# Softmax sums inverted on 128x16 tiles after a trip through memory, in both attentions of a decoder layer

## The diff under test

In both attentions VectorE now copies the 128x512 tile of sums out of PSUM. The sync engine's queue writes one row for each head and half to DRAM, reads the sums back as 128x16 values, VectorE inverts these, and the queue writes them to DRAM and reads them back repeated over the partitions (32 or 64 each). Before, self-attention had only the write of the rows and the repeated read, and cross-attention had no trip. The last unit of each attention still inverts the whole tile. In self-attention the product of the output with the reciprocals comes one block later (`j == 5`, not 4), and the load of the mask is issued ahead of the trip. In cross-attention the product comes ten blocks later (`j == 13`, not 3); the store of the output and the load of the keys, queries and values for the iteration after next follow it in the same queue.

```diff
@@ self_attention, sync
     sp.wait_ge(s_dst, 64 * (u + 1))
+    if not inverted:
+        sp.dma_start(few_sums[:], few(sum1_dram, p, b)).then_inc(s_few, 16)
+        sp.wait_ge(s_inv, u + 1)
+        sp.dma_start(few(rsum1_dram, p, b), few_inverse[:]).then_inc(s_ist, 16)
+        sp.wait_ge(s_ist, 16 * u + 16)
...
     u = 2 * p
+    load_mask(u + 1, 0)
     spread(u, p, 0)
-    load_mask(u + 1, 0)
     store(u, p, 0)
...
-    spread(u + 1, p, 1)
     if not last:
         load_mask(u + 2, 0)
+    spread(u + 1, p, 1, inverted=last)
     store(u + 1, p, 1)
@@ self_attention, vector
-    dve.reciprocal(rden_sb[:], m_ps[0][:]).then_inc(s_dsb, 1)
+    if last:
+        dve.reciprocal(den_sb[:], m_ps[0][:]).then_inc(s_dsb, 1)
+    else:
+        dve.tensor_copy(den_sb[:], m_ps[0][:]).then_inc(s_dsb, 1)
+
+def invert(u):
+    dve.wait_ge(s_few, 16 * u + 16)
+    dve.reciprocal(few_inverse[:], few_sums[:]).then_inc(s_inv, 1)
...
-    if j == 4 and not f0:
+    if j == 3 and not f0:
+        invert(u - 1)
+    if j == 5 and not f0:
         quotient(u - 1)
@@ cross_attention, sync
+def spread(it, f):
+    c = NH * it + f
+    sp.wait_ge(s_dsb, c + 3)
+    for h in range(4):
+        sp.dma_start(sum2_dram[it, f, h:h + 1, :], den_sb[f][32 * h:32 * h + 1, :]).then_inc(s_dst, 16)
+    sp.wait_ge(s_dst, 64 * c + 64)
+    sp.dma_start(few_sums[f][:], few(sum2_dram, it, f)).then_inc(s_few, 16)
+    sp.wait_ge(s_inv, c + 1)
+    sp.dma_start(few(rsum2_dram, it, f), few_inverse[f][:]).then_inc(s_ist, 16)
+    sp.wait_ge(s_ist, 16 * c + 16)
+    for h in range(4):
+        sp.dma_start(r_bc[f][32 * h:32 * h + 32, :], rsum2_dram[it, f, h:h + 1, :].to_broadcast([32, HALF]))\
+            .then_inc(s_rb, 16)
...
+    spread(it, 0)
     store(it, 0)
+    if not (last and par == 1):
+        spread(it, 1)
     store(it, 1)
     if not last:
         load(it + 2, par)
@@ cross_attention, vector
 def collect_sums(it, f):
     dve.wait_ge(s_den, NH * it + f + 1)
-    dve.reciprocal(den_sb[f][:], den_ps[:]).then_inc(s_dsb, 1)
+    dve.tensor_copy(den_sb[f][:], den_ps[:]).then_inc(s_dsb, 1)
+
+def invert(it, f):
+    dve.wait_ge(s_few, 16 * (NH * it + f) + 16)
+    dve.reciprocal(few_inverse[f][:], few_sums[f][:]).then_inc(s_inv, 1)
+
+def quotient(it, f):
+    dve.wait_ge(s_rb, 64 * (NH * it + f) + 64)
     dve.wait_ge(s_osb, NH * it + f + 3)
-    dve.wait_ge(s_dsb, NH * it + f + 3)
-    dve.tensor_tensor(o_sb[f][:], o_sb[f][:], den_sb[f][:], ALU.mult).then_inc(s_quot, 1)
+    dve.tensor_tensor(o_sb[f][:], o_sb[f][:], r_bc[f][:], ALU.mult).then_inc(s_quot, 1)
+
+def finish(it, f, j):
+    if j == 3:
+        collect_sums(it, f)
+    if j == 8:
+        invert(it, f)
+    if j == 13:
+        quotient(it, f)
```

More of the change, by code:

```diff
@@ L80, in decoder_layer @@
         attnT_dram = scratch("attnT_dram", (B, PAIRS, P, N))
+        sum1_dram = scratch("sum1_dram", (B, PAIRS, 2, N))
         rsum1_dram = scratch("rsum1_dram", (B, PAIRS, 2, N))
+        sum2_dram = scratch("sum2_dram", (B * GROUPS, NH, 4, HALF))
+        rsum2_dram = scratch("rsum2_dram", (B * GROUPS, NH, 4, HALF))
         x1_dram = scratch("x1_dram", (B, N, D))
@@ L110, in self_sem @@
             return self_sems[-1]
-        self_attention(nc, self_sem, x, wqkv, qk_scale, mask, mask_min, attnT_dram, rsum1_dram, ident, ones, ones_block, s_const,
+        self_attention(nc, self_sem, x, wqkv, qk_scale, mask, mask_min, attnT_dram, (sum1_dram, rsum1_dram), ident, ones, ones_block, s_const,
                        scratch, flags, flag[0], load_first)
@@ L135, in decoder_layer @@
         s_ffn = sem("ffn_loads")
-        cross_attention(nc, sem, q2_dram, k2_dram, v2_dram, attn2T_dram, ones,
+        cross_attention(nc, sem, q2_dram, k2_dram, v2_dram, attn2T_dram, sum2_dram, rsum2_dram, ones,
                         (norm2_q, norm2_k, mask_min, flags), (win, bin_, w1, b1, w2, b2, wout, bout), ffn_tiles, s_ffn)
@@ L152, in decoder_layer, with self_attention @@
         feed_forward(nc, sem, attn2T_dram, xwo, x1_dram, ident, ones, ffn_tiles, s_ffn, out)
-def self_attention(nc, sem, x, wqkv, qk_scale, mask, mask_min, attnT_dram, rsum1_dram, ident, ones, ones_block, s_const,
+def self_attention(nc, sem, x, wqkv, qk_scale, mask, mask_min, attnT_dram, sum_drams, ident, ones, ones_block, s_const,
                    scratch, flags, flag, load_first):
@@ L159, in sbo @@
             return outer.enter_context(nc.sbuf_tensor(name, shape, dt))
+        sum1_dram, rsum1_dram = sum_drams
         xnT_hi = sbo("xnT_hi", [P, DC, T], F32R)
@@ L323, in self_attention @@
             o_sb = sb("o_sb", [P, N])
-            rden_sb = sb("rden_sb", [P, HALF])
+            den_sb = sb("den_sb", [P, HALF])
+            few_sums, few_inverse = (sb(k, [P, 2 * N // P]) for k in ("few_sums", "few_inverse"))
             r_bc = sb("r_bc", [P, N])
@@ L352, in self_attention @@
             s_rb, s_quot = sem("a_rb"), sem("a_quot")
+            s_few, s_inv, s_ist = sem("a_few"), sem("a_inv"), sem("a_ist")
             s_mask, s_min = sem("a_mask"), sem("a_min")
@@ L359, in _, with few, spread @@
             def _(sp):
-                def spread(u, p, b):
+                def few(dram, p, b):
+                    return dram[b, p].rearrange("h t -> (h t)").rearrange("(q v) -> q v", q=P)
+                def spread(u, p, b, inverted=False):
                     sp.wait_ge(s_dsb, u + 1)
@@ L365, in spread @@
                             r = 32 * (2 * f + h)
-                            sp.dma_start(rsum1_dram[b, p, h:h + 1, f * HALF:(f + 1) * HALF],
-                                         rden_sb[r:r + 1, :]).then_inc(s_dst, 16)
+                            sp.dma_start((rsum1_dram if inverted else sum1_dram)[b, p, h:h + 1, f * HALF:(f + 1) * HALF],
+                                         den_sb[r:r + 1, :]).then_inc(s_dst, 16)
                     sp.wait_ge(s_dst, 64 * (u + 1))
+                    if not inverted:
[3 more added lines that the diff above has]
+                        sp.wait_ge(s_ist, 16 * u + 16)
                     if not (isinstance(u, int) and u == 0):
@@ L673, in add, with collect_sums @@
                             dve.tensor_tensor(acc[:], acc[:], probs[j % 2][f][:], ALU.add).then_inc(s_acc, 1)
-                def invert_sums(u, first=False):
+                def collect_sums(u, first=False, last=False):
                     dve.wait_ge(s_den, u + 1)
@@ L722, in body @@
                             squares(u + 2, 0)
-                        invert_sums(u, f0)
+                        collect_sums(u, f0, not nxt)
                 squares(0, 0, first=True)
@@ L1262, in _, with cross_attention @@
                                 pe.matmul(ps[g][:], ones_block[:], k_sq[:, g % 2, :], start=True, stop=True).then_inc(s_norm, 1)
-def cross_attention(nc, sem, q2_dram, k2_dram, v2_dram, attn2T_dram, ones,
+def cross_attention(nc, sem, q2_dram, k2_dram, v2_dram, attn2T_dram, sum2_dram, rsum2_dram, ones,
                     flag_data, ffn_drams, ffn_tiles, s_ffn):
@@ L1280, in cross_attention @@
         den_sb = [sb(f"d_den{f}", [P, HALF]) for f in range(NH)]
+        few_sums, few_inverse = ([sb(f"d_few{k}{f}", [P, 4 * HALF // P]) for f in range(NH)] for k in ("s", "i"))
+        r_bc = [sb(f"d_rbc{f}", [P, HALF]) for f in range(NH)]
         NS = 3
@@ L1291, in cross_attention @@
         s_osb, s_dsb, s_quot = sem("d_osb"), sem("d_dsb"), sem("d_quot")
+        s_dst, s_few, s_inv, s_ist, s_rb = sem("d_dst"), sem("d_few"), sem("d_inv"), sem("d_ist"), sem("d_rb")
         s_b2z = sem("d_b2z")
@@ L1325, in load, with few @@
                 sp.dma_start(v_sb[par][:], v2_dram[it]).then_inc(s_v[par], 16)
+            def few(dram, it, f):
+                return dram[it, f].rearrange("h t -> (h t)").rearrange("(q v) -> q v", q=P)
+            def spread(it, f):
[11 more added lines that the diff above has]
+                        .then_inc(s_rb, 16)
             def store(it, f):
@@ L1503, in body @@
                         add(i, par, 0, j)
-                        if j == 3 and not (first and par == 0):
-                            collect_sums(it - 1, 1)
+                        if not (first and par == 0):
+                            finish(it - 1, 1, j)
                     collect(it, 0)
@@ L1508, in body @@
                         add(i, par, 1, j)
-                        if j == 3:
-                            collect_sums(it, 0)
+                        finish(it, 0, j)
                     collect(it, 1)
@@ L1515, in _ @@
                 body(i, False)
-            collect_sums(ITS - 1, 1)
+            dve.wait_ge(s_den, NH * ITS)
+            dve.reciprocal(r_bc[1][:], den_ps[:]).then_inc(s_dsb, 1)
+            dve.wait_ge(s_osb, NH * ITS + 2)
+            dve.wait_ge(s_dsb, NH * ITS + 2)
+            dve.tensor_tensor(o_sb[1][:], o_sb[1][:], r_bc[1][:], ALU.mult).then_inc(s_quot, 1)
             dve.wait_ge(s_flag, 1)
```

## The computation

```python
def _softmax(x, axis=-1):
    return jax.nn.softmax(x, axis=axis)
# self-attention: b, n = 2, 1024; 16 heads of 64
    q = _l2norm(q) * q_scale
    k = _l2norm(k) * k_scale
    attn = jnp.einsum('bhid,bhjd->bhij', q, k) * DH ** (-0.5)
    attn = jax.nn.softmax(attn, axis=-1)
    out = jnp.einsum('bhij,bhjd->bhid', attn, v)
...
# cross-attention: 1024 queries, 2048 keys; 16 heads of 32
    attn = jnp.einsum('bhqd,bhkd->bhqk', qh / temperature, kh)
    attn = jnp.where(mask[:, None, :, :] == 0, NEG, attn)
    attn = jax.nn.softmax(attn, axis=-1)
    out = jnp.einsum('bhqk,bhkd->bhqd', attn, vh)
...
    x = x + self_attention(layernorm(x))
    x = x + cross_attention(layernorm(x), ctx)
    x = x + ffn(layernorm(x))
```

## The kernel as it stood

| what | us |
|---|---|
| median of 3 runs (lowest, highest) | 1999.77 (1992.76, 2004.16) |
| the profiled execution: its own time, its span | 1986.58, 1984.8 |
| busy in the span: TensorE (PE), VectorE (DVE), ScalarE (ACT) | 1774.6 (89%), 1360.0 (69%), 1087.9 (55%) |
| start of the first and last self-attention reciprocal | 132.0, 844.5 |
| start of the first and last cross-attention reciprocal | 1311.0, 1846.2 |

### One profiled run, no edit

One profiled execution on the slowest core, in us unless ns is written; L12 is line 12 of the kernel. 1 busy time (PEld: TensorE's weight loads), 2 busy tenths in 40 slices (PEclk: granted clock), 3 DMA queues, 4 the chain that ended last, 5 costly groups with the idle time before them and its releaser, 6 DMA issues. The chain is left out here.

```text
span 1984.8 us, 34358 instructions
## 1 busy us (share of the span) xinstructions
PE 1774.6 (89%) x13008; PEld 1066.5 (54%) x13008; DVE 1360.0 (69%) x1364; ACT 1087.9 (55%) x1365; POOL 145.4 (7%) x102
## 2 busy tenths in 40 slices
PE   4799999999999999949996998699999999999586
PEld 4666666666666666437775777233333333333364
DVE  6366666666666666733333554599999999999585
ACT  2355555555555555523333222588888888888233
POOL 1111111111111111000000120000000000000000
PEclk8899999999999999969998999799999999999797
DMA  3001111111111111335557352502202202200411
GB/s 128 11 22 59 43 59 42 58 42 58 42 58 42 58 42 59 107 138 192 185 185 237 99 199 75 218 7 93 96 7 97 93 7 96 92 9 10 137 62 64
DMA packets 89586, 165.24 MB, mean 83 GB/s; under 512 B 9648, under 2 KB 42928, under 8 KB 86384
## 3 DMA queue, kind: packets, MB, share of 16 engines
q1 hardware_dynamic: 89456, 163.50, 24.3%
HBM read 108.82 MB, written 54.66 MB: 82 GB/s over the span
## 5 line engine op out<-in xcount | busy, mean ns | idle before, releaser
L1460 ACT ACTIVATE d_p<-d_sc 128x1024 f32<-128x1024 f32 x512 | 497.2, 1023 | 95.2 <-PE d_sc L1374 91.5
L1485 DVE TENSOR_TENSOR d_acc<-d_acc,d_p 128x2048 f32<-128x2048 f32 x192 | 440.0, 2292 | 14.2 <-ACT d_p L1460 5.4
L578 ACT ACTIVATE probs<-sc_ps 128x1024 f32<-128x1024 f32 x256 | 248.6, 1022 | 108.7 <-PE sc_ps L480 89.1
L1387 PE MATMUL d_ops<-d_p,d_v 128*32 128x512 f32 x2048 | 273.6, 606 | 12.1 <-DVE d_o L1490 12.1
L491 PE MATMUL o_ps<-probs,qkv 128*64 128x512 f32 x1024 | 247.7, 605 | 0.0
L673 DVE TENSOR_TENSOR pacc<-pacc,probs 128x1024 f32<-128x1024 f32 x192 | 225.9, 1220 | 14.6 <-ACT probs L578 14.6
L453 PE MATMUL m_ps<-w_hi,xnT_hi 128*128 128x384 f32 x512 | 180.3, 352 | 20.9 <-DVE klo L658 8.5
L561 ACT ACTIVATE sq<-m_ps 128x256 f32<-128x256 f32 x128 | 49.3, 385 | 236.3 <-PE m_ps L455 236.3
L454 PE MATMUL m_ps<-w_lo,xnT_hi 128*128 128x384 f32 x512 | 173.9, 340 | 0.0
L455 PE MATMUL m_ps<-w_hi,xnT_lo 128*128 128x384 f32 x512 | 173.8, 340 | 0.0
L637 DVE TENSOR_REDUCE ss<-sq 128x8 f32<-128x512 f32 x64 | 43.8, 685 | 171.3 <-ACT qkv L562 171.3
(11 more groups left out here) (184 smaller groups left out, 2704.9 us busy)
## 6 DMA issues: line engine op xcount, KB each, us to landing
mask_sb<-mask SPq DMA_DIRECT2D x32, 512.0 KB, 4.6
r_bc<-rsum_dram SPq DMA_DIRECT2D x32, 256.0 KB, 3.9
attnT_dram<-o_sb SPq DMA_DIRECT2D x16, 512.0 KB, 3.1
k_dram<-c_khi SPq DMA_DIRECT2D x32, 256.0 KB, 2.8
k_dram<-c_klo SPq DMA_DIRECT2D x32, 256.0 KB, 3.0
v_dram<-c_v SPq DMA_DIRECT2D x32, 256.0 KB, 2.9
boraw<-attnT_dram SPq DMA_DIRECT2D x8, 1024.0 KB, 8.5
d_khi<-k_dram SPq DMA_DIRECT2D x8, 1024.0 KB, 5.6
```

Source lines behind the costliest of these rows:

```text
L578: act.activation(probs[j % 2][f][:], sc_ps[f][:], ACT.Exp, scale=DH ** -0.5).then_inc(s_pr, 1)
L1387: last = pe.matmul(o_ps[32 * h:32 * h + 32, :], v_sb[par][:, j, 32 * h:32 * h + 32], probs[s % NP][:, h * HALF:(h + 1) * HALF], start=(j = ...
L1460: act.activation(probs[s % NP][:, pair * 2 * HALF:(pair + 1) * 2 * HALF], sc_ps[group(par, s, pair) % NS][:], ACT.Exp, scale=DK ** -0.5).t ...
L1485: dve.tensor_tensor(acc[f][:], acc[f][:], probs[s % NP][:], ALU.add).then_inc(s_acc, 1)
```

## Expected

The prediction took VectorE to bound cross-attention, with TensorE close behind, and TensorE to bound self-attention. It summed 21 us saved in cross-attention and about 6 us in self-attention to 27 us less, 1973 us, range 1953 to 1998 us.

## On the chip

Change in run time: -1.1%.

The changed kernel took 1976.88 us (median of 4 runs, 1963.71 to 1980.54), the kernel before on the same chip 1998.84 us (4 runs): a ratio of 0.9886, with a 95% interval from 0.9848 to 0.9923. That is 22 us less. The profiled execution of the changed kernel took 1974.62 us, with a span of 1972.8 us.

A forecast was written before the change was run, and what follows sets the result against it.

The forecast's parts named there:

- VectorE bound cross-attention before: Cross-attention: VectorE, busy 507.7 of 535.2 us (33.8 a half), was the limit, with TensorE close behind at 500.5 us.
- The new cost: Cross-attention, each half: a copy like the 0.69 us one and a 128x16 reciprocal of some 0.2 us replace a 3.36 us reciprocal.
- the path from VectorE to TensorE: Cross-attention: VectorE's late additions keep buffers of probabilities from ScalarE, and so scores from TensorE; no size given.
- so TensorE's 33.4 us becomes the limit and at most 2.3 us a half can be had: Cross-attention: with VectorE at 31.4 us plus about 1 us of waiting, TensorE limits; at most 34 us in all.
- the loads were taken to hold up the trip: Cross-attention: sums queue perhaps 8 us behind some 22 us of loads; the small reciprocal may wait microseconds in every second half.
- 21 us were forecast: Cross-attention: 1.4 us saved a half, 21 us in all, less than the ceiling because of the loads.
- The sum for the other side: Cross-attention: 8 stalls of some 6 us, less the savings, give about 2010 us; slower had chance 0.09.
- I forecast 6 us: Self-attention, bound by TensorE: of its 8.0 us wait for the reciprocal to free its PSUM tile, about 6 us come back.

## Afterwards

### Why the prediction was right in direction, near in size partly by luck, and wrong about the path and the limit

The measured gain was 22 us (1998.84 to 1976.88 us), the forecast 27, and the time fell into the range.

**The main cause.** In cross-attention VectorE no longer came late to the handover between two halves. TensorE may not write the next half's output into its single PSUM tile before VectorE has copied the last one out; before, its matmuls waited 12.1 us for that copy, in 11 places, and after the change not at all. From the trace of the kernel before, in cross-attention's window, TensorE's waits and then ScalarE's (total, times, longest in us):

```profile
PE d_sc L1374 <- ACT d_p L1460: 18.5, 65, 1.7
PE d_ops L1387 <- DVE d_o L1490: 12.1, 11, 1.7
...
ACT d_p L1460 <- PE d_sc L1374: 69.6, 219, 1.9
ACT d_p L1460 <- DVE d_acc L1485: 3.3, 14, 0.2
```

With the cross-attention part alone the stretch from the first to the last inversion of its sums fell from 535.2 to 521.2 us and the kernel from 1996.23 to 1972.83. With nothing but a copy in place of the reciprocal, and no trip through memory, the stretch was 523.1 us with that wait gone too. So it is the 2.4 to 2.7 us of VectorE's time in each half that did it, not the route of the reciprocals.

**Right: VectorE bound cross-attention before.** Its work of 33.8 us a half and its wait of 1.1 us for the sums made 34.9 of 35.7 us (34.3 and 1.0 of 35.8 in a regular half, of the length that most halves share), and taking work off it shortened the stretch. The new cost was sized right as well: the copy took 0.69 us, the 128x16 reciprocal 0.245 (0.2 forecast).

**Wrong: the path from VectorE to TensorE.** The prediction had VectorE's late additions keep buffers of probabilities from ScalarE, and so scores from TensorE. ScalarE waited for those additions 3.3 us in all, never longer than 0.2. What VectorE's lateness cost went straight to TensorE, at the copy of the output tile, and the prediction doesn't name that wait.

**Wrong: "so TensorE's 33.4 us becomes the limit and at most 2.3 us a half can be had".** What took over was the ring of ScalarE and TensorE, 2.18 us a block: one exponential of a first pair of heads, the twelve score matmuls that its PSUM slot allows, and the next exponential. It makes 34.9 us a half. It was there before the change too: between two handovers the exponentials of a block began 2.18 us after those of the last (1602.49, 1604.66, 1606.84), and only the handover added to that. A regular half went from 35.8 to 34.8 us, so about 1 us a half could be had, some 15 us and not 34; the stretch gave 11.0 with the whole change and 14.0 with its cross-attention part alone. With 64 columns taken off the first exponential of each block the stretch fell by another 12.7 us, from 524.2 to 511.5; with the same columns taken off the second it fell by 0.9. TensorE's busy time had said 93.5% before; of the 34.7 us left, 18.5 were waits for ScalarE inside the ring, which VectorE's relief hardly touched (17.1 after). The rows that showed it were there to be asked for: ScalarE waited 69.6 us for scores in 219 places of that window.

**Mis-sized: the loads were taken to hold up the trip.** I counted 22 us for the loads of an iteration, by 5.6 us for 1 MB one after the other, and a stall of some microseconds in every second half. The five loads, 4 MB, are all issued within 3 us, and the last lands 11.6 us after its own issue: 13.8 us for all, so the landing time of one megabyte was no price per megabyte. The trip behind them began as they ended. VectorE did not wait for the trip once, and the stretch without it was only some 1 us shorter, once a single wait of 3.4 or 3.5 us of TensorE, of unknown cause, is taken from both. The Trainium skill, "DMA: Bandwidth & Descriptors" (Anatomy of one DMA), puts a fixed cost of about 2 us on a transfer and lets only the rest grow with the bytes. The trace agrees in kind, on another path than the page's: the small reads of 8 KB landed after 1.6 us.

**Luck in the size.** Two errors met, a ceiling too high by some 20 us and a loss in the trip that wasn't there, so 21 us were forecast where the stretch gave 11 to 14. The sum for the other side, about 2010 us, left out the 6 us counted for self-attention; with them it is some 2003.

**Right, a little small: self-attention.** I forecast 6 us, from the 8.0 us in which the projection waited for the reciprocal to free its PSUM tile. With that part alone the stage fell by 8.0 us, from 712.5 to 704.5, and the kernel by 10 us (ratio 0.995); after the change no such wait is listed. That the two figures are equal is in part chance: 2.5 us of TensorE's other waits in the stage went too, and 2.1 us came new, in 12 short waits for another result of VectorE. VectorE's 43.7 us of waits for the mask fell to 0.9 with the earlier mask load. That load was not tried by itself; the waits of TensorE that went leave nothing for it to have bought.

**Not foreseen: a loss and a gain outside the change.** One subtraction on VectorE in the output projection took 6.63 us, not 2.28, when an addition on GpSimd had begun just before it; the stretch then took 112.4 to 113.6 us and not 105.5 to 107.2. It struck one of two traces of the unchanged kernel (105.5 and 112.4 us), so single traces of this program differ by 7 us without any change. The first trace of the kernel before was a lucky one (1986.58 us, where the timed runs had a median near 1999) and the trace after was not, so these two differ by 12 us where the medians differ by 22. Where both traces lost, they differ by 20.2: 7.5 us in self-attention, 10.8 in cross-attention.

### What to carry to other kernels

When an engine that is nearly always busy is relieved, ask what the next limit's cycle is, and not only its busy time: two engines that hand a few buffers back and forth have a pace of their own, the time once round the ring, and the waits of each for the other in many short places are its mark. A test is cheap: shorten one operation of the ring and the same operation beside it. Before a difference of two traces is explained by a change, a second trace of the old kernel shows how much of it comes and goes by itself.

### What the runs showed of the hardware

The race between VectorE and GpSimd was the surprise. In the output projection VectorE runs two subtractions in a row, and GpSimd an addition beside them. In five of sixteen cases the addition began 1.97 to 2.16 us after the first subtraction, and VectorE lost 4.4 us; in the other eleven it began 2.18 to 2.36 us after, and GpSimd lost some 2.1. So 0.02 us separate the latest loss from the earliest win. The Trainium skill, "SBUF — State Buffer" (Who interferes with whom), says that a VectorE instruction with two inputs in SBUF and a GpSimd instruction that reads SBUF contend for a shared port, that such contention is an exclusive lock, and that the order of issue decides who is blocked. The traces agree: both inputs of the subtraction and both of the addition lie in SBUF, and in the second trace of the kernel before the held subtraction ended 2.15 us after the addition did, so it ran nearly its whole 2.28 us behind it.

Behind that stall TensorE also ran slower. In the second trace of the kernel before it had been idle for 5.57 us, and the window that follows shows a mean granted clock of 0.56, so mostly 1.2 GHz, the lower of its two levels, and not 2.4. The first matmul after the wait took 0.80 us. At the same place of the first trace the wait was 1.21 us, the granted clock stayed at 1.00, and that matmul took 0.50. The window in the second trace:

```profile
1149.20:1156.00 6.80, 6.80 (x18) 5.38 (x19) 1.19 (x3) 1.23 (x2) 0.00 (x0) 0.56 0.41 154
```

The thirteen matmuls after the wait followed each other at 0.43 us and not at 0.23, some 2.5 us more. With the 4.4 us by which the wait was longer, that makes the 6.9 us that the stage lost.
